# Attentional factorization machine: the joint table filled by DMA behind the first rows, an unrolled gather program, and the linear term moved behind the last scores

## The chip, the cores and the metric

The kernel runs on one core of a Trainium2 chip. The metric is device time in microseconds of that core, as a median of runs; lower is better. Every array is float32 but the indices.

## What is computed

32 fields and a batch of 2048; the indices `x` choose rows of an embedding table of 12,500 rows by 64 and of a column `w1`. All 496 pairs of fields are multiplied, sent through a 64x64 layer with ReLU and scored; the scores weigh the products.

```python
V = emb_v[x]                                  # 32 x 2048 x 64
iu, ju = np.triu_indices(F, k=1)              # 496 pairs
VV = V[iu] * V[ju]
hid = jax.nn.relu(jnp.einsum('pbk,kh->pbh', VV, at_w) + at_b)
score = jnp.einsum('pbh,ho->pbo', hid, at_h)
pooled = jnp.sum(VV * score, axis=0)
logit = pooled @ p + w0 + jnp.sum(w1[x], axis=0)
prob = jax.nn.sigmoid(logit)
```

## The kernel before

The batch is worked off in 32 **fills** of 64 samples. A fill needs 16 gathers (indirect DMAs of 128 rows each, 8 per group `g` of two), issued by GpSimd (POOL) into one of two buffers `rows`. TensorE (PE) transposes the rows into PSUM (`turn`, L509; for fill 0 `first_turn`, L521, in two halves), ScalarE (ACT) copies them to `V` (`keep_v`, L419) and makes two masked copies `pV` (`keep_pv`, L430), and PE makes the Gram matrices of the samples from those (`grams`, L575). VectorE (DVE) multiplies pairs into `X` (L403). A fill has 16 **rounds**: `hidden` (L545) puts `w_sb` times `X` into a slot of `Z`, ACT applies the ReLU into `H` (L490), and after rounds 3, 7, 11 and 15 `scores` (L560) adds two of the eight score steps to `SG`; the last two steps of a fill are done in the next one. Then DVE multiplies scores with the masked Gram matrix (`weigh`, L364) and sums (`sum_pairs`, L370) into `part`. The rows for fill t+1 are turned before round 8 of fill t, and the Gram matrices of fill t+1 made after round 15.

The order on each engine is written out by hand; semaphores join the engines. `over_fills` writes out fill 0 and fill 31 and puts the others into a loop.

Fills 0 and 1 gather 256-byte rows from `emb_v`. For fills 2 to 31 the row and its `w1` come from a **joint table** in DRAM (`table`, 66 numbers per row: w1, 64 embeddings, w1), which the kernel makes itself: SP loads `emb_v` into `raw` and `w1` into `raw_w1` at the start (L221, L222), DVE and ACT copy both into `joined` (`join`, half each), and after the rows of fill 0 have landed (L230) SP stores `joined` and the 212 rows of `tail` into `table` (L231, L234). POOL waits for all three stores (L288) before it gathers fill 2. Before every fill POOL copies the fill's indices to `idx_stage` (L254), waits for that copy, and issues the 16 gathers (L265); fills 4 to 31 are a loop. `w1` of fills 0 and 1 is gathered by 32 gathers of their own at the end of POOL's program (L273); for the other fills ACT copies it out of `rows` (`keep_w1`, L445).

At the end PE runs `linear_term` (L615: 16 products of `w1_all` with a 128-row selector `pick`, each adding to `logit` in a bank of `SG`), then the last two score steps; when DVE has summed the last pairs, PE adds `part` (L627), ACT applies the sigmoid (L495) and SP stores the result.

Of the kernel before, what the change touches and what calls it, by code (L numbers as in the profile page):

```python
# [22 lines left out]

# [6 lines left out]
QUARTERS = 4  # L30
NB = BATCH // QUARTERS
NM = NB // QUARTERS
FILL_M = 4
# [23 lines left out]
TAIL = (VOCAB - MAIN) // TAIL_RUN  # L57
HALF_CHUNKS = ((0, CHUNKS // 2), (CHUNKS // 2, CHUNKS))
# [25 lines left out]
def afm_kernel(nc, r_x, emb_v, at_w, at_b, at_h, p, w0, w1, out):  # L84
# [11 lines left out]
    with ctx:  # L96
# [26 lines left out]
        pick = sb("pick", [128, QUARTERS, 2 * QUARTERS - 1])  # L123
# [4 lines left out]
        idx_stage = [sb(f"idx_stage{i}", [128, QUARTERS, FILL_M], uint32) for i in range(2)]  # L128
        raw = sb("raw", [128, CHUNKS, RUN, EMB])
# [23 lines left out]
        logit = SG[0][0:QUARTERS, :, :].rearrange("a b j -> a (b j)")  # L153
# [4 lines left out]
        idx_staged = sem("idx_staged")  # L158
        raw_loaded = [sem(f"raw_loaded{k}") for k in range(2)]
        tail_loaded = sem("tail_loaded")  # L160
        tail_joined = sem("tail_joined")
        rows_joined = [sem(f"rows_joined{k}") for k in range(2)]
# [47 lines left out]
        def _(sp):  # L210
# [9 lines left out]
            for k, (c0, c1) in enumerate(HALF_CHUNKS):  # L220
                sp.dma_start(raw[:, c0:c1, :, :], chunks(emb_v, c0, c1)).then_inc(raw_loaded[k], 16)  # L221
                sp.dma_start(raw_w1[:, c0:c1, :], w1[0:MAIN, :].rearrange("(c p r) o -> p c (r o)", p=128, r=RUN)[:, c0:c1, :]  # L222
                             ).then_inc(raw_loaded[k], 16)
            sp.dma_start(tail[:, :, 1:1 + EMB], last_rows[0]).then_inc(tail_loaded, 16)
            sp.dma_start(tail_w1[:, :], w1[MAIN:VOCAB, :].rearrange("(p r) o -> p (r o)", r=TAIL_RUN)).then_inc(tail_loaded, 16)
# [6 lines left out]
            sp.wait_ge(tail_loaded, 32)  # L232
            sp.wait_ge(tail_joined, 2)
            sp.dma_start(last_rows[1], tail[:, :, :]).then_inc(table_stored, 16)  # L234
# [5 lines left out]
        def _(pool):  # L240
# [9 lines left out]
            def gather(t, parity, source):  # L250

                stage = idx_stage[parity]
                joint = source is flat
                nc.gpsimd.tensor_copy(stage[:, :, :],  # L254
                                      (joint_idx if joint else idx)[:, :].rearrange("p (a m) -> p a m", a=QUARTERS)[:, :, bass.ds(t * FILL_M, FILL_M)]
                                      ).then_inc(idx_staged, 1)
                pool.wait_ge(idx_staged, t + 1)
                pool.nop(nofuse=True)
                for g in range(2):
                    for m in range(FILL_M):  # L260
                        for half in range(2):
                            at = bass.IndirectOffsetOnAxis(ap=stage[:, 2 * half + g, m:m + 1], axis=0)
                            c0, c1 = (0, ROW) if joint else (EMB_AT[half], EMB_AT[half] + EMB)
                            arrived = rows_gathered[parity] if joint else (first_rows[g], second_rows)[t]
                            pool.indirect_dma_start(out=rows[parity][:, g * FILL_M + m, half, c0:c1], out_offset=None,  # L265
                                                    in_=source, in_offset=at).then_inc(arrived, 16)

            def gather_w1(t):

                for Q in range(QUARTERS):  # L270
                    for n in range(t * FILL_M, (t + 1) * FILL_M):
# [382 lines left out]
```

## Time and profile before

| | us |
|---|---|
| median of 3 runs | 862.23 (859.27 to 862.92) |
| the profiled execution | 859.77 |
| its span, first to last instruction | 858.0 |

| engine | busy us | share of the span |
|---|---|---|
| PE | 797.8 | 93% |
| DVE | 701.8 | 82% |
| ACT | 646.8 | 75% |
| POOL | 597.1 | 70% |

Times inside the trace count from the first instruction. A timeline row gives start, duration, engine, line, operation, what is written and read, how many instructions it merges, and in brackets how long the engine was idle before it and what ended that. A row of the chain of waits gives start, duration and the work. A row of the stretches gives the stretch, its length, the busy time of each engine with its instruction count, the granted share of TensorE's clock, the busy share of the 16 DMA engines, and GB/s.

### The profile page before, as it was taken

Reading aid. Unit: us, or ns where it says so; the run is one execution under the profiler, and the core shown is the slowest. Engines: PE = TensorE matmul, PEld = TensorE weight load, DVE = VectorE, ACT = ScalarE, POOL = GpSimd, SP = SyncE. Lnnn points to the kernel's source line nnn. Section 1 sums busy time; section 2 is a strip of 40 time slices with the busy share of each in tenths; the row PEclk is TensorE's granted clock in tenths of the full one; section 3 lists DMA queues with packets and bytes.
Section 4 is the critical chain, followed back from the end, with each engine's and each line's share of the span. In section 5 each row is a group of like instructions: output and inputs, shape, how many; then the busy total and the mean of one; then the engine's idle time right before and its main releaser. Section 6 shows DMA issues by size and latency. Waiting matters only on the chain.

```text
span 858.0 us, 30622 instructions
## 1 busy us (share of the span) xinstructions
PE 797.8 (93%) x12588; PEld 344.4 (40%) x12588; DVE 701.8 (82%) x1181; ACT 646.8 (75%) x677; POOL 597.1 (70%) x584
## 2 busy tenths in 40 slices
PE   0549899999999999999999999999999999999998
PEld 0124244444444444444344444443444444444443
DVE  4356788888998888898988888998888889988882
ACT  2327677888787788788877787888777887887784
POOL 6725777777677777776777777676777667667770
PEclk9868999999999999999999999999999999999999
DMA  8882635888635834853466358682567543758200
GB/s 177 50 135 27 25 26 24 22 24 24 19 22 24 24 17 23 22 18 24 22 23 24 16 24 23 17 23 20 24 23 24 22 15 24 22 20 24 6 1 2
DMA packets 23310, 24.18 MB, mean 28 GB/s; under 512 B 11832, under 2 KB 11901, under 8 KB 23293
## 3 DMA queue, kind: packets, MB, share of 16 engines
q0 software_dynamic: 17408, 17.07, 54.3%
q1 hardware_dynamic: 5237, 6.82, 2.4%
q8 instruction: 13, 0.21, 0.1%
q10 hardware_dynamic: 648, 0.03, 0.0%
q14 instruction: 4, 0.03, 0.0%
HBM read 20.59 MB, written 3.31 MB: 28 GB/s over the span
## 4 chain that ended last, share of the span: by engine, by line
PE 83%; DMA 6%; POOL 4%; issue 3%; DVE 3%; SPq 0%; ACT 0%; DVEq 0%; POOLq 0%
PE Z L545 49%; PE SG L560 26%; PE SG L575 5%; POOL rows L265 4%; DMA table<-tail 3%; PE Z L509 3%; DVE X L403 3%; DMA rows<-in_L_rec_emb_v_dram,idx_stage 1%; DMA rows<-table,idx_stage 1%; PE SG L615 0%; DMA idx_raw<-in_r_x_dram 0%; DVE part L370 0%; SPq L213 0%; ACT y_sb L495 0%; SPq L231 0%
## 5 line engine op out<-in xcount | busy, mean ns | idle before, releaser
L403 DVE TENSOR_TENSOR X<-V 128x992 f32<-128x992 f32 (+15 forms) x1024 | 636.2, 691 | 51.9 <-PE Z L545 33.7
L490 ACT ACTIVATE H<-Z,bias 128x1024 f32<-128x1024 f32 x512 | 536.7, 1118 | 119.6 <-PE Z L545 116.2
L265 POOL DMA_INDIRECT rows<-table,idx_stage x480 | 492.3, 1026 | 175.5 <-issue 143.4
L545 PE MATMUL Z<-X,w_sb 64*64 64x512 f32 x4096 | 474.7, 601 | 9.0 <-issue 5.7
L560 PE MATMUL SG<-H,score_w 128*32 128x496 f32 (+15 forms) x4096 | 249.9, 383 | 2.3 <-issue 2.3
L545 PEld LDWEIGHTS Z<-X,w_sb 64*64 64x64 f32 x4096 | 153.9, 133 | 242.8 <-issue 237.6
L560 PEld LDWEIGHTS SG<-H,score_w 128*32 128x32 f32 x4096 | 110.1, 110 | 207.3 <-issue 112.2
L430 ACT ACTIVATE pV<-V,pmask 128x1024 f32<-128x1024 f32 x64 | 81.0, 1268 | 0.0
L364 DVE TENSOR_TENSOR prod<-SG,gram 128x496 f32<-128x496 f32 x32 | 21.6, 674 | 72.6 <-PE SG L560 72.6
L419 ACT COPY V<-Z 128x1024 f32<-128x1024 f32 x31 | 31.4, 1012 | 57.2 <-PE Z L509 57.2
L254 POOL COPY idx_stage<-joint_idx 128x16 uint32 (+1 forms) x30 | 37.6, 1255 | 39.2 <-ACT w_all L445 20.6
L575 PE MATMUL SG<-V,pV 128*32 128x32 f32 x4096 | 52.2, 199 | 2.1
L575 PEld LDWEIGHTS SG<-V,pV 128*32 128x32 f32 x4096 | 47.8, 109 | 9.6 <-issue 7.0
L509 PE MATMUL Z<-ident,rows 128*128 128x128 f32 x248 | 34.7, 284 | 13.6 <-DMA rows<-in_L_rec_emb_v_dram,idx_stage 9.4
L265 POOL DMA_INDIRECT rows<-in_L_rec_emb_v_dram,idx_stage x32 | 32.9, 1028 | 10.8 <-issue 9.1
L273 POOL DMA_INDIRECT w_all<-in_L_rec_w_dram,idx x32 | 32.0, 1000 | 9.7 <-issue 9.7
L356 DVE TENSOR_TENSOR gram<-SG,upper 128x496 f32<-128x496 f32 x32 | 21.6, 675 | 20.8 <-PE SG L575 20.6
L509 PEld LDWEIGHTS Z<-ident,rows 128*128 128x128 f32 x248 | 27.2, 143 | 15.8 <-issue 9.6
L521 PE MATMUL SG<-ident,rows 128*128 128x128 f32 x8 | 2.2, 425 | 29.4 <-DMA rows<-in_L_rec_emb_v_dram,idx_stage 29.4
L370 DVE TENSOR_REDUCE part<-prod 128x496 f32 (+1 forms) x32 | 21.0, 657 | 0.0
L521 PEld LDWEIGHTS SG<-ident,rows 128*128 128x128 f32 x8 | 1.4, 207 | 30.3 <-issue 26.0
L445 ACT COPY w_all<-rows 128x8 f32 x60 | 10.1, 237 | 0.0
(43 smaller groups left out, 32.0 us busy)
## 6 DMA issues: line engine op xcount, KB each, us to landing
rows<-table,idx_stage POOLq DMA_INDIRECT x480
table<-joined SPq DMA_DIRECT2D x2, 1584.0 KB
raw<-in_L_rec_emb_v_dram SPq DMA_DIRECT2D x2, 1536.0 KB, 9.9
rows<-in_L_rec_emb_v_dram,idx_stage POOLq DMA_INDIRECT x32, 7.1
w_all<-in_L_rec_w_dram,idx POOLq DMA_INDIRECT x32
idx_raw<-in_r_x_dram SPq DMA_DIRECT2D x4, 64.0 KB, 2.2
table<-tail SPq DMA_DIRECT2D x1, 54.7 KB
tail<-in_L_rec_emb_v_dram SPq DMA_DIRECT2D x1, 53.0 KB
```

The source lines that it names most:

```text
L254: nc.gpsimd.tensor_copy(stage[:, :, :], (joint_idx if joint else idx)[:, :].rearrange("p (a m) -> p a m", a=QUARTERS)[:, :, bass.ds(t * FI ...
L265: pool.indirect_dma_start(out=rows[parity][:, g * FILL_M + m, half, c0:c1], out_offset=None, in_=source, in_offset=at).then_inc(arrived, 16)
L273: pool.indirect_dma_start(out=w1_all[:, Q, n:n + 1], out_offset=None, in_=w1, in_offset=at).then_inc(w1_first, 16)
L356: nc.vector.tensor_tensor(gram[parity][:, :, 1:FIELDS], SG[parity][:, :, 1:FIELDS], upper[:, 1:FIELDS].unsqueeze(1).to_broadcast(shape), A ...
L403: last_one = nc.vector.tensor_tensor(xo, vj, vi.unsqueeze(3).to_broadcast(shape), ALU.mult)
L419: nc.scalar.copy(V[parity][:, :, :], Z[:, slot, :, :].rearrange("p g (b f) -> p (g b) f", f=FIELDS)).then_inc(v_ready, 1)
L430: nc.scalar.activation(pV[:, :, half, :, :], V[parity][:, :, :].rearrange("p b (i c) -> p b c i", c=2), ACT.Copy, scale=pmask[:, half:half ...
L490: nc.scalar.activation(H[:, s % H_SLOTS, :, COLS * g:COLS * g + COLS], Z[:, z_slot(r), :, :], ACT.Relu, bias=bias[:, 0:1]).then_inc(hid_re ...
L509: last = nc.tensor.transpose(Z[:, TURN_SLOT, g, 128 * m:128 * m + 128], embs[:, g * FILL_M + m, 1:1 + 2 * EMB], ident[:, :])
L545: done = nc.tensor.matmul(Z[64 * par:64 * par + 64, z_slot(r), half, :], w_sb[k, :], X[k, s % X_SLOTS, par, COLS * g:COLS * g + COLS], sta ...
L560: last = nc.tensor.matmul(SG[parity][at:at + 32, :, j0:FIELDS], score_w[:, slot, :], hid.rearrange("p (b j) -> p b j", j=nj), start=(s == ...
L575: last = nc.tensor.matmul(SG[parity][at:at + 32, b, :], pV[:, g * GROUP + b, half, :, :].rearrange("p c i -> p (c i)"), V[parity][:, g * G ...
```

## The change

- **Table.** `raw` and the copies of `join` are gone. SP loads all of `w1` first, waits until the rows of fill 0 have landed, then loads the tail and 12 pieces of `emb_v` straight into `joined`, in which a row's 64 numbers stand 66 apart. POOL copies `w1` into `joined` and `tail` (four copies between the gathers of fills 0 and 1). SP then stores the tail, and the halves of `joined` as their loads land.
- **Fill 2 plain.** `PLAIN_FILLS` is 3: fill 2 too is gathered from `emb_v`, and POOL waits for the table before fill 3. `w1` of three fills now needs 48 gathers of its own: one after each of fills 4 to 31, the rest behind fill 31.
- **Unrolled POOL program.** No loop, no `idx_stage`: the gathers read their offsets from `idx` or `joint_idx`.
- **Fill 1's rows later.** PE turns them behind round 15 of fill 0 instead of ahead of round 8; ACT's copies for fill 1 follow fill 0's last ReLU.
- **End.** `linear_term` stands behind the last scores, its 16 products are cut into 32-row pieces on four row tiles, one per quarter, each with a PSUM bank of `Z`, where `logit` now lies. `part` is added in 8 products instead of 2.

```diff
+PLAIN_FILLS = 3
...
-        logit = SG[0][0:QUARTERS, :, :].rearrange("a b j -> a (b j)")
+        logit = Z[0:QUARTERS, 0:2, :, 0:NM].rearrange("a s h m -> a (s h) m")
...
-            for k, (c0, c1) in enumerate(HALF_CHUNKS):
-                sp.dma_start(raw[:, c0:c1, :, :], chunks(emb_v, c0, c1)).then_inc(raw_loaded[k], 16)
...
+            sp.dma_start(raw_w1[:, :, :], w1[0:MAIN, :].rearrange("(c p r) o -> p c (r o)", p=128, r=RUN)).then_inc(w1_loaded, 16)
...
             for g in range(2):
                 sp.wait_ge(first_rows[g], 16 * GATHERS // 2)
+            sp.dma_start(tail[:, :, 1:1 + EMB], last_rows[0]).then_inc(tail_loaded, 16)
             for k, (c0, c1) in enumerate(HALF_CHUNKS):
-                sp.wait_ge(rows_joined[k], 3)
+                for c in range(c0, c1):
+                    sp.dma_start(joined[:, c, :, 1:1 + EMB], chunks(emb_v, c, c + 1)[:, 0, :, :]).then_inc(joined_loaded[k], 16)
+            sp.wait_ge(w1_joined, 4)
+            sp.wait_ge(tail_loaded, 16)
+            sp.dma_start(last_rows[1], tail[:, :, :]).then_inc(table_stored, 16)
+            for k, (c0, c1) in enumerate(HALF_CHUNKS):
+                sp.wait_ge(joined_loaded[k], 16 * (c1 - c0))
                 sp.dma_start(chunks(table, c0, c1), joined[:, c0:c1, :, :]).then_inc(table_stored, 16)
...
-                nc.gpsimd.tensor_copy(stage[:, :, :],
...
+            for half in range(2):
+                nc.gpsimd.memset(rows[0][:, :, half, W1_AT[half]], 0.0).then_inc(w1_cleared, 1)
+            pool.wait_ge(idx_ready, 1)
+            gather(0)
+            pool.wait_ge(w1_loaded, 32)
+            for c in (0, 1 + EMB):
+                nc.gpsimd.tensor_copy(joined[:, :, :, c], raw_w1[:, :, :]).then_inc(w1_joined, 1)
+                nc.gpsimd.tensor_copy(tail[:, :, c], tail_w1[:, :]).then_inc(w1_joined, 1)
+            pool.wait_ge(idx_ready, 2)
+            gather(1)
+            pool.wait_ge(first_turned, 2)
+            gather(2)
+            pool.wait_ge(rows_turned, 1)
+            pool.wait_ge(idx_ready, 4)
+            pool.wait_ge(table_stored, 16 * 3)
+            gather(3)
+            for t in range(4, FILLS):
                 pool.wait_ge(rows_turned, t - 2)
                 pool.wait_ge(w1_kept, 2 * (t - 3))
...
+                gather(t)
+                gather_w1(1)
+            gather_w1(PLAIN_FILLS * GATHERS)
...
+                if first:
+                    keep_v(1, 1)
+                    for half in range(2):
+                        keep_pv(1, 1, half)
...
-                    if r == TURN_BEFORE and not last:
+                    if r == TURN_BEFORE and not first and not last:
...
+                    if first and r == ROUNDS - 1:
+                        pe.wait_ge(hid_ready, ROUNDS - 2)
+                        turn(1, 1)
...
-                for q in range(QUARTERS):
-                    for Q in range(QUARTERS):
-                        nc.tensor.matmul(by_q[:, q, :], pick[:, q, QUARTERS - 1 - Q:2 * QUARTERS - 1 - Q],
...
+                pe.wait_ge(hid_ready, ROUNDS * FILLS)
+                for Q in range(QUARTERS):
+                    for q in range(QUARTERS):
+                        rng = slice(32 * q, 32 * q + 32)
+                        nc.tensor.matmul(logit[:, q, :], pick[rng, QUARTERS - 1 - Q:2 * QUARTERS - 1 - Q],
+                                         w1_all[rng, Q, :], start=(Q == 0), stop=False,
+                                         tile_position=(32 * q, 0), skip_group_check=True)
...
-            linear_term()
             for s in LAST_STEPS:
                 scores(FILLS - 1, (FILLS - 1) % 2, s)
+            linear_term()
```

On SP, from behind the index load to the store of the result (`raw_w` and `tail_w` are `raw_w1` and `tail_w1`), before:

```order
L221 DMA raw<-in_L_rec_emb_v_dram 128x6x512
L222 DMA raw_w<-in_L_rec_w_dram 128x6x8
L221 DMA raw<-in_L_rec_emb_v_dram 128x6x512
L222 DMA raw_w<-in_L_rec_w_dram 128x6x8
L224 DMA tail<-in_L_rec_emb_v_dram 53x4x64
L225 DMA tail_w<-in_L_rec_w_dram 53x4
L231 DMA table<-joined 128x6x528 x2
L234 DMA table<-tail 53x264
```

and now:

```order
L220 DMA raw_w<-in_L_rec_w_dram 128x12x8
L221 DMA tail_w<-in_L_rec_w_dram 53x4
L224 DMA tail<-in_L_rec_emb_v_dram 53x4x64
L227 DMA joined<-in_L_rec_emb_v_dram 128x8x64 x12
L230 DMA table<-tail 53x264
L233 DMA table<-joined 128x6x528 x2
```

The wait for fill 0's rows stood ahead of the stores and now stands ahead of the load of `tail`, so that loads and stores both lie behind it; the two loads of 6x512 contiguous numbers per partition have become 12 of 8 pieces of 64.

On PE, in fill 0, from the first two score steps to the Gram matrices of fill 1, before:

```order
L560 MATMUL SG<-H,score_w 32x16x29 x4
L560 MATMUL SG<-H,score_w 32x16x3 x4
L509 MATMUL Z<-ident,rows 128x128 x8
L545 MATMUL Z<-X,w_sb 64x512 x16
L560 MATMUL SG<-H,score_w 32x16x27 x4
L560 MATMUL SG<-H,score_w 32x16x5 x4
L560 MATMUL SG<-H,score_w 32x16x25 x4
L560 MATMUL SG<-H,score_w 32x16x7 x4
L545 MATMUL Z<-X,w_sb 64x512 x16
```

and now:

```order
L541 MATMUL SG<-H,score_w 32x16x29 x4
L541 MATMUL SG<-H,score_w 32x16x3 x4
L526 MATMUL Z<-X,w_sb 64x512 x16
L541 MATMUL SG<-H,score_w 32x16x27 x4
L541 MATMUL SG<-H,score_w 32x16x5 x4
L541 MATMUL SG<-H,score_w 32x16x25 x4
L541 MATMUL SG<-H,score_w 32x16x7 x4
L526 MATMUL Z<-X,w_sb 64x512 x16
L490 MATMUL Z<-ident,rows 128x128 x8
```

The eight transposes of fill 1's rows have moved past the eight rounds and two score steps that stood behind them.

On PE, the end of the program, before:

```order
L615 MATMUL SG<-w_all,pick 4x128 x16
L560 MATMUL SG<-H,score_w 32x16x19 x4
L560 MATMUL SG<-H,score_w 32x16x13 x4
L560 MATMUL SG<-H,score_w 32x16x17 x4
L560 MATMUL SG<-H,score_w 32x16x15 x4
L627 MATMUL SG<-part,pick_Q 4x496
L627 MATMUL SG<-part,pick_Q 4x16
```

and now:

```order
L541 MATMUL SG<-H,score_w 32x16x19 x4
L541 MATMUL SG<-H,score_w 32x16x13 x4
L541 MATMUL SG<-H,score_w 32x16x17 x4
L541 MATMUL SG<-H,score_w 32x16x15 x4
L599 MATMUL Z<-w_all,pick 4x128 x16
L611 MATMUL Z<-part,pick_Q 4x124 x4
L611 MATMUL Z<-part,pick_Q 4x4 x4
```

The 16 products of the linear term have moved past the last two score steps, behind which DVE's last work is released.

## Rows read from the trace of the kernel before

**Rows 1.** The stretches of the span (columns as above).

```profile
0.00:26.00 26.00, 0.00 (x0) 0.00 (x1) 8.84 (x61) 4.80 (x7) 16.24 (x24) 1.00 0.86 150
94.87:836.00 741.13, 732.54 (x11747) 316.30 (x11751) 645.36 (x1044) 599.87 (x630) 541.38 (x522) 1.00 0.57 21
```

**Rows 2.** The chain of waits, 0 to 100 us, DMA steps alone.

```profile
26.91 10.94 DMA rows<-in_L_rec_emb_v_dram,idx_stage
...
38.98 29.48 DMA table<-tail
...
89.58 5.25 DMA rows<-table,idx_stage
```

**Rows 3.** The timeline of PE, 37 to 95 us.

```profile
37.89 1.07 PE L521 MATMUL SG<-ident,rows 128*128 128x128 f32 x4 [3.39 <-DMA rows<-in_L_rec_emb_v_dram,idx_stage]
...
63.22 1.94 PE L509 MATMUL Z<-ident,rows 128*128 128x128 f32 x8 [9.41 <-DMA rows<-in_L_rec_emb_v_dram,idx_stage]
65.09 5.43 PE L545 MATMUL Z<-X,w_sb 64*64 64x512 f32 x32
...
75.91 1.94 PE L560 MATMUL SG<-H,score_w 128*32 128x368 f32 x32
77.67 1.86 PE L575 MATMUL SG<-V,pV 128*32 128x32 f32 x128
79.68 3.66 PE L545 MATMUL Z<-X,w_sb 64*64 64x512 f32 x32 [0.16 <-issue]
...
94.87 1.09 PE L509 MATMUL Z<-ident,rows 128*128 128x128 f32 x8 [4.17 <-DMA rows<-table,idx_stage]
```

**Rows 4.** The timeline of PE, `turn` of fills 3, 4 and 31.

```profile
121.24 1.09 PE L509 MATMUL Z<-ident,rows 128*128 128x128 f32 x8
146.31 1.09 PE L509 MATMUL Z<-ident,rows 128*128 128x128 f32 x8
...
812.19 1.09 PE L509 MATMUL Z<-ident,rows 128*128 128x128 f32 x8
```

**Rows 5.** The timeline of POOL, gathers of fills 0 and 1 (first, slowest, last).

```profile
5.45 0.31 POOL L254 COPY idx_stage<-idx 128x16 uint32<-128x16 uint32 x1 [3.77 <-DVE idx L310]
6.67 1.21 POOL L265 DMA_INDIRECT rows<-in_L_rec_emb_v_dram,idx_stage  x1 [0.91 <-POOL idx_stage L254]
...
14.43 2.20 POOL L265 DMA_INDIRECT rows<-in_L_rec_emb_v_dram,idx_stage  x1 [0.30 <-issue]
...
26.91 0.94 POOL L265 DMA_INDIRECT rows<-in_L_rec_emb_v_dram,idx_stage  x1 [0.30 <-issue]
...
49.71 0.94 POOL L265 DMA_INDIRECT rows<-in_L_rec_emb_v_dram,idx_stage  x1 [0.30 <-issue]
```

**Rows 6.** The timeline of ACT, copies for fill 1.

```profile
65.20 1.01 ACT L419 COPY V<-Z 128x1024 f32<-128x1024 f32 x1 [15.32 <-PE Z L509]
...
69.86 1.27 ACT L430 ACTIVATE pV<-V,pmask 128x1024 f32<-128x1024 f32 x1
```

**Rows 7.** DMA queues, 18 to 22 us: packets, MB, share of 16 engines.

```profile
q1 hardware_dynamic: 101, 0.03, 2.8%
```

**Rows 8.** DMA queues, 39.5 to 52 us.

```profile
q0 software_dynamic: 189, 0.19, 56.6%
q1 hardware_dynamic: 984, 2.06, 42.1%
```

**Rows 9.** DMA queues, 65.8 to 68.5 us.

```profile
q1 hardware_dynamic: 43, 0.04, 5.3%
```

**Rows 10.** The stretch 96.0 to 99.4 us.

```profile
96.00:99.40 3.40, 3.40 (x20) 1.06 (x24) 1.32 (x2) 2.12 (x2) 2.61 (x3) 0.50 0.42 26
```

**Rows 11.** The chain of waits, 835 us to the end.

```profile
847.95 3.37 PE SG L615 x31
851.31 1.90 PE SG L560 x26
...
853.30 0.69 DVE prod L364
...
854.01 0.68 DVE part L370
```

More of the change, by code:

```diff
@@ new lines, in gather, with gather_w1 @@
+                            pool.indirect_dma_start(out=rows[t % 2][:, g * FILL_M + m, half, c0:c1], out_offset=None,
+                                                    in_=source,
+                                                    in_offset=bass.IndirectOffsetOnAxis(ap=at_rows[:, col:col + 1], axis=0)
+                                                    ).then_inc(arrived, 16)
+            plain_w1 = iter([(Q, n) for n in range(PLAIN_FILLS * FILL_M) for Q in range(QUARTERS)])
+            def gather_w1(k):
+                for Q, n in itertools.islice(plain_w1, k):
+                    at = bass.IndirectOffsetOnAxis(ap=idx[:, Q * NM + n:Q * NM + n + 1], axis=0)
+                    pool.indirect_dma_start(out=w1_all[:, Q, n:n + 1], out_offset=None, in_=w1,
+                                            in_offset=at).then_inc(w1_first, 16)
@@ L412, in _, with keep_v @@
         def _(act):
-            def keep_v(t, parity, slot, first):
+            def keep_v(t, parity):
                 act.wait_ge(rows_turned, t)
-                if not first:
+                if not (isinstance(t, int) and t == 1):
                     act.wait_ge(x_ready, ROUNDS * (t - 1))
                     act.wait_ge(gram_ready, t - 1)
-                nc.scalar.copy(V[parity][:, :, :], Z[:, slot, :, :].rearrange("p g (b f) -> p (g b) f", f=FIELDS)
+                nc.scalar.copy(V[parity][:, :, :], Z[:, TURN_SLOT, :, :].rearrange("p g (b f) -> p (g b) f", f=FIELDS)
                                ).then_inc(v_ready, 1)
@@ L431, in keep_pv @@
                                      ACT.Copy, scale=pmask[:, half:half + 1]).then_inc(pv_ready, 1)
-            def join(k):
-                c0, c1 = HALF_CHUNKS[k]
-                act.wait_ge(raw_loaded[k], 32)
-                for c in (0, 1 + EMB):
-                    nc.scalar.copy(joined[:, c0:c1, :, c], raw_w1[:, c0:c1, :]).then_inc(rows_joined[k], 1)
-                nc.scalar.copy(joined[:, c0:c1, :, 1:1 + EMB], raw[:, c0:c1, :, :]).then_inc(rows_joined[k], 1)
             def keep_w1(t, parity):
@@ L461, in first_keep_v @@
                 nc.scalar.copy(V[0][:, g * GROUP:(g + 1) * GROUP, :], SG[1][:, :, :]).then_inc(first_v, 1)
-            join(1)
-            act.wait_ge(tail_loaded, 32)
-            for c in (0, 1 + EMB):
-                nc.scalar.copy(tail[:, :, c], tail_w1[:, :]).then_inc(tail_joined, 1)
             first_keep_v(0)
@@ L470, in relus @@
                 for r in range(ROUNDS):
-                    if not last:
+                    if not last and not first:
                         if r == 8:
-                            keep_v(t + 1, 1 - parity, TURN_SLOT, first)
+                            keep_v(t + 1, 1 - parity)
                         if r == 10:
                             keep_pv(t + 1, 1 - parity, 0)
-                        if r == 12 and not first:
+                        if r == 12:
                             keep_w1(t + 1, 1 - parity)
@@ L534, in hidden @@
                 pe.wait_ge(x_ready, ROUNDS * t + r + 1)
-                if r == TURN_BEFORE + 2 and not last:
+                if r == TURN_BEFORE + 2 and not first and not last:
                     pe.wait_ge(v_ready, t + 1)
```

89 lines of the change are left out of this document (22 added, 67 removed).

## The prediction

> **What bounds the kernel now.** I read the stretches first. From 94.87 to 836 us PE is busy in 732.5 of 741.1 us [rows 1]: there the end is set by PE's own work, which the change leaves as it is, and nothing that POOL, DVE or ACT save counts. The `turn` of fill 3 starts at 121.24 and that of fill 31 at 812.19 [rows 4], 690.95 us for 28 fills, 24.68 each. What can move is the head, until PE never waits again, and the tail behind its last scores.
>
> The head is read from the chain of waits and from PE's timeline. Three DMA steps carry it [rows 2]: the rows of fill 0 land at 37.85, 10.94 us after their last gather was issued; then the table is stored, from 38.98 to 68.46; then the 16 gathers of fill 2, the last landing at 94.82. PE pays for them in waits: nothing to do before 26 us [rows 1], 3.39 us ahead of the second half of fill 0, 9.41 us ahead of `turn(1)`, 4.17 us ahead of `turn(2)` [rows 3]. So I ask when `turn(3)` starts after the change, against 121.24 before.
>
> **Fill 0's rows.** Without `idx_stage` the first gather loses 0.31 us of copy and a 0.91 us wait [rows 5]. One gather took 2.20 us instead of 0.94 while DVE joined the table; the join is gone, so 1.26 us go too. The last gather starts at 26.91 - 1.22 - 1.26 = 24.4. Its landing is bounded by 5.25 us (fill 2, no load or store beside it) and 10.94 us (with bulk loads before it) [rows 2]: 29.7 to 35.4. The loads now come later, so I take a value near the lower end, 31, some 7 us earlier than before. The two memsets of POOL fall into its 3.77 us wait for the indices [rows 5] and cost nothing; were the indices earlier, they would cost some tenths.
>
> **Fill 0 and fill 1 on PE.** From the second half's transposes to the wait for fill 1's rows went 63.22 - 9.41 - 37.89 = 15.9 us, and the rest of a fill's rounds up to the last score step in it 75.91 - 65.09 = 10.8 us [rows 3]. Now there is no wait between them: 31 + 15.9 + 10.8 = 57.7 for `turn(1)`. Its rows: POOL is free at 25.4, makes four small copies (1 to 1.5 us, bounded by the COPY of 0.31 us each [rows 5], with w1 landed long before) and issues 16 gathers 1.25 us apart (6.67 to 26.91 in 15 steps, less the two long ones [rows 5]): the last starts at 45.8. It lands 5.25 to 13.5 us later (fill 1 before: 49.71 [rows 5] to 63.2 [rows 3]), at 51 to 59. I take 58 for `turn(1)`.
>
> Moving `turn(1)` to the end has a price: nothing of fill 1 is ready when fill 0 ends. Turn 1.1 (as at 94.87), `V` 1.01, two `pV` of 1.27 [rows 6], Gram matrices 1.86 [rows 3], one after the other, are 6.5 us, and only the second pair of score steps covers some of it; the first round of fill 1 starts at 64.5. From there to `turn(2)` PE needs 94.87 - 4.17 - 79.68 = 11.0 us [rows 3]: 75.5. Fill 2's gathers follow fill 1's without waiting, the last at 65.8, landed at 71 to 79. I take `turn(2)` at 77 and, a fill of 24.7 later, `turn(3)` **due at 101.7**.
>
> **The table.** This is the term that decides. SP starts after 31 us. The 12 loads are 12 x 1024 pieces of 256 bytes, 768 per DMA engine. The trace has the same kind of piece once: `tail`, 53 partitions of four such rows, loaded beside the gathers. In 4 us 101 packets passed [rows 7], 25 per us. That they passed on one engine is my reading of `tail`'s store: once the other stores were done its packets took 5.3% of 16 engines [rows 9], 0.85 of one, one after the other. At 25 per us and engine, 768 take 31 us; `joined` is full at about 63. The bounds: alone, 2.8% x 16 x 4 us / 101 = 17.7 ns a piece, 768 of them 13.6 us; at the worst the stretching that the stores suffered beside the gathers. A store packet took 42.1% x 16 x 12.5 us / 984 = 86 ns [rows 8], 1536 of them on 16 engines 8.2 us, and yet the stores took 29.48 us [rows 2], 3.6 times as much; 3.6 x 13.6 = 49 us. Then the stores: 8.2 us alone, 29.5 beside gathers. The first half is queued while loads still run, the tail now goes ahead of the halves, and gathering stops when fill 2 has landed (about 77), so I take 17 us behind 63: the table is **stored at 80**; bounds 31 + 13.6 + 8.2 = 53 and 31 + 49 + 29.5 = 110.
>
> Beside this stands a rule that speaks against the change. The Trainium skill, "DMA: Bandwidth & Descriptors", Specifications, asks for at least 512 B per transfer for line rate; its section "Why small descriptors are slow" gives 27% overhead for 256 B. The trace agrees in direction and is harsher: 17.7 ns for 256 B against 86 ns for 2112 B is 1.7 times the time per byte. By the page's 27% (an estimate) a piece would cost 1.27 / 1.7 of what I put, the loads 23 us instead of 31, the table would be stored at 72, and the sum would be that of the first rival, 839; the row decides.
>
> From the table to the turn: before, 68.46 to 94.82 [rows 2], 26.4 us, less the 1.2 us of staging: 25.2. So fill 3 lands at 80 + 25.2 = 105.2, 3.5 us behind 101.7, and that is `turn(3)`: 121.24 - 105.2 = **16.0 us gained**. The wait may cost more than itself. After the wait of 4.17 us before, PE ran 3.4 us at a granted clock of 0.50 [rows 10], its 1.2 GHz level, and that fill took 121.24 - 94.87 = 26.4 us, 1.7 more than the mean. I charge these 1.7: **14.3** remain.
>
> **From fill 4 on.** POOL issues 17 gathers instead of 16 and a copy: 17 x 1.25 = 21.3 us against 24.68, hidden. `w1` of fills 0 to 2 is 48 gathers, 28 of them spread, 20 or so at the end: 25 us that begin about when fill 31's rows are gathered, more than a fill ahead of need, under PE's last fill and a half; without that cover they would cost up to 25 us. The unrolled program costs nothing as POOL is not waited for.
>
> **The tail.** The chain runs last scores, weigh (0.69), sum (0.68), last product [rows 11]. Ahead of the last score step stood 3.37 us of linear term. Moved behind it, the linear term runs beside DVE's 1.4 us. Cut into four row tiles it takes a quarter, 0.85 us, if the tiles run at once (as PE's 64x64 products in four tiles do: 16 rounds fit in a fill of 24.68), and the four products of `part` take about the 0.99 us they took; that ends some tenths after DVE. Gain 3.4, bounded by 0.4 (tiles one after the other: 3.37 + 0.99 - 1.4 = 3.0 lost again).
>
> **Sum.** 14.3 + 3.4 = 17.7 us. Against the profiled execution's 859.77 that is 842.1; that execution lies 2.5 us under the median, and I carry the gain to the median: 862.23 - 17.7 = 844.5, **845**.
>
> **Rivals.**
> - *The table is hidden* (stored by 76): `turn(3)` at 101.7, no wait and no slow clock: 19.5 + 3.4 = 22.9, 839. For it: loads alone need 13.6 us, and POOL's first 48 gathers leave the engines free at times. Against: rows 8, both queues filled the engines.
> - *Slower: the small pieces are late.* Beside gathers an engine passes a few packets per gather packet; near the slow bound the table is stored at 105 to 110, `turn(3)` comes at 130 to 135, 9 to 14 later, 1.7 for the clock: 862 + 11 to 16 - 3.4, about 872. It decides from a table at about 98 on (98 + 25.2 + 1.7 - 121.24 = 3.7, what the tail gives). For it: the 512 B rule above points this way, and the slowest engine's rate counts, not the mean. Against: rows 7.
> - *The gathers become the bound.* With 16 per fill they fit in 24.68, 1.54 us each; if they need that, 17 need 26.2 and PE waits 1.5 us in each of 27 fills: 40 us, 885. Against: the DMA share is 0.57 in the steady stretch [rows 1].
> - *The linear term does not overlap* (the part of the change that may not do what it says): 3.0 us lost, 848.
>
> **Chances.** Forecast 0.55, hidden table 0.20, late table 0.09, gathers the bound 0.04, no overlap 0.07; 0.05 lie between the forecast and the late table, near no change. A measurement here tells about 0.5% (4.3 us) from no change. Faster 0.55 + 0.20 + 0.07 = 0.82 and a little of the rest, 0.83; same 0.05; slower 0.12. The range takes in the hidden table with 2 us to spare, and late tables up to 97: 837 to 862. The forecast's own range is 839 to 851 (table from 76 to 85).
>
> **What would show it.** Right: fill 0 landed near 31; a short wait of PE ahead of `turn(3)` ended by fill 3's rows; the last table store at 76 to 85; no wait from then on; the linear term within 1 us beside `weigh`. Wrong: `turn(3)` off 105 by more than 5; fill 0's last gather landing over 8 us after its issue; PE waits in the middle fills; a store end past 98.

## The result, and the profile after

The changed kernel takes 866.72 us (median of 24 runs, 864.39 to 871.27), the kernel before 862.74 beside it (24 runs). The ratio is 1.0048, with a 95% interval of 1.0034 to 1.0062: slower by half a per cent, where 845 us and a range up to 862 were forecast. The profiled execution took 866.71 us with a span of 864.9, against 859.77 and 858.0 before.

The landmarks are the turns, as in [rows 4]. PE's timeline of the changed kernel (start, duration, engine, line, operation, tiles, count, and in brackets the idle time before it and what ended it):

```profile
57.95 1.94 PE L490 MATMUL Z<-ident,rows 128*128 128x128 f32 x8 [5.14 <-DMA rows<-in_L_rec_emb_v_dram,idx]
63.43 1.17 PE L556 MATMUL SG<-V,pV 128*32 128x32 f32 x93 [0.45 <-ACT pV L418]
72.25 0.75 PE L556 MATMUL SG<-V,pV 128*32 128x32 f32 x35 [7.65 <-issue]
85.01 2.51 PE L526 MATMUL Z<-X,w_sb 64*64 64x512 f32 x13 [2.33 <-issue]
90.41 1.09 PE L490 MATMUL Z<-ident,rows 128*128 128x128 f32 x8
...
123.52 1.94 PE L490 MATMUL Z<-ident,rows 128*128 128x128 f32 x8 [8.36 <-DMA rows<-table,joint_idx]
150.33 1.09 PE L490 MATMUL Z<-ident,rows 128*128 128x128 f32 x8
822.41 1.09 PE L490 MATMUL Z<-ident,rows 128*128 128x128 f32 x8
```

The rows with L490 are the turns of fills 1, 2, 3, 4 and 31. Set beside those of before they split the loss:

| stretch | before | after | difference |
|---|---|---|---|
| start to `turn(3)` | 121.24 | 123.52 | +2.28 |
| `turn(3)` to `turn(4)` | 25.07 | 26.81 | +1.74 |
| `turn(4)` to `turn(31)` | 665.88 | 672.08 | +6.20 |
| `turn(31)` to the end of the span | 45.81 | 42.49 | -3.32 |

The sum is +6.90 us, the difference of the spans. So nothing was gained in the head, 6.2 us were lost in middle fills that were thought untouched, and the tail gave about what was put.

The head is read from the chain of waits of the changed kernel (start, duration, work). It answers to [rows 2]:

```profile
25.77 4.51 DMA rows<-in_L_rec_emb_v_dram,idx
...
31.19 4.13 SPq L227
...
58.68 10.16 SPq L227
...
82.01 5.44 DMA joined<-in_L_rec_emb_v_dram
87.45 0.02 issue
87.47 10.26 DMA table<-joined
97.73 0.02 issue
```

Fill 0 has landed at 30.28, as forecast. Then SP's queue needs from 31.19 to 87.45 to get `joined` loaded: SP itself is held while it issues (one of the 12 loads took 10.16 us). The stores take 10.26, and the table stands at 97.73, where 68.46 was before and 80 forecast.

The middle is read by taking one line's instructions in the stretch from `turn(4)` to `turn(31)` (stretch, its length, PE and PEld busy with counts, granted clock, DMA share, GB/s). The Gram matrices before (L575), then after (L556):

```profile
146.31:812.19 665.88, 43.29 (x3456) 40.01 (x3456) 1.00 0.60 21
```

```profile
150.33:822.41 672.08, 48.58 (x3456) 43.50 (x3456) 1.00 0.57 21
```

The same 3456 products are busy 5.3 us longer, at full clock. Their groups on the two pages (before, after) show what ends the idle time too:

```profile
L575 PE MATMUL SG<-V,pV 128*32 128x32 f32 x4096 | 52.2, 199 | 2.1
```

```profile
L556 PE MATMUL SG<-V,pV 128*32 128x32 f32 x4096 | 57.4, 201 | 11.3 <-issue 7.7
```

The 11.3 us of idle time are mostly the one stall of 7.65 us above: PE stops in the middle of fill 1's 128 products and waits for nothing that the profile shows. The only thing that arrives for it there is a packet of instructions. The DMA queues of 64.6 to 72 us (packets, MB, share of 16 engines):

```profile
q0 software_dynamic: 149, 0.15, 68.6%
q1 hardware_dynamic: 1276, 0.32, 19.7%
q8 instruction: 1, 0.02, 0.8%
```

Gathers (q0) and table loads (q1) hold the engines, and one packet of the instruction queue q8 lands in this time, before 71 us.

The tail, from the chain of waits after, answers to [rows 11]:

```profile
855.70 3.59 PE SG L541 x64
859.28 0.98 PE Z L599 x32
860.27 2.05 PE Z L611 x16
862.32 0.02 issue
862.34 0.68 ACT y_sb L476
```

The linear term (L599) takes 0.98 us on four row tiles instead of 3.37.

### The profile page after: what moved, and what is told of

The parts are those of the page before. It is cut to its first block, busy times and chain, and to the rows that moved or that the text cites. A ratio compares the mean times of both kernels' runs of the same rounds, so it can differ in the third digit from the quotient of the medians.

```text
span 864.9 us, 30490 instructions
## 1 busy us (share of the span) xinstructions
PE 804.5 (93%) x12600; PEld 348.4 (40%) x12600; DVE 699.2 (81%) x1175; ACT 642.8 (74%) x672; POOL 589.9 (68%) x574
## 3 DMA queue, kind: packets, MB, share of 16 engines
q0 software_dynamic: 17920, 17.08, 53.3%
## 4 chain that ended last, share of the span: by engine, by line
PE 84%; SPq 6%; POOL 4%; DMA 3%; issue 2%; ACT 0%; DVE 0%; POOLq 0%
PE Z L526 49%; PE SG L541 26%; SPq L227 6%; PE SG L556 5%; POOL rows L259 4%; PE Z L490 4%; DMA table<-joined 1%; DMA joined<-in_L_rec_emb_v_dram 1%; DMA rows<-in_L_rec_emb_v_dram,idx 1%; DMA rows<-table,joint_idx 0%; DMA idx_raw<-in_r_x_dram 0%; PE Z L611 0%; SPq L213 0%; PE Z L599 0%; SPq L224 0%
## 5 line engine op out<-in xcount | busy, mean ns | idle before, releaser
L259 POOL DMA_INDIRECT rows<-table,joint_idx x464 | 494.3, 1065 | 205.4 <-issue 135.1
L556 PE MATMUL SG<-V,pV 128*32 128x32 f32 x4096 | 57.4, 201 | 11.3 <-issue 7.7
L259 POOL DMA_INDIRECT rows<-in_L_rec_emb_v_dram,idx x48 | 47.4, 988 | 18.2 <-issue 14.2
L556 PEld LDWEIGHTS SG<-V,pV 128*32 128x32 f32 x4096 | 51.5, 110 | 20.6 <-issue 17.1
L270 POOL DMA_INDIRECT w_all<-in_L_rec_w_dram,idx x48 | 46.5, 969 | 14.6 <-issue 14.6
L490 PE MATMUL Z<-ident,rows 128*128 128x128 f32 x248 | 35.6, 289 | 13.5 <-DMA rows<-table,joint_idx 8.4
L490 PEld LDWEIGHTS Z<-ident,rows 128*128 128x128 f32 x248 | 28.0, 146 | 16.3 <-issue 14.5
```

The source lines that it names most:

```text
L259: pool.indirect_dma_start(out=rows[t % 2][:, g * FILL_M + m, half, c0:c1], out_offset=None, in_=source, in_offset=bass.IndirectOffsetOnAxi ...
L270: pool.indirect_dma_start(out=w1_all[:, Q, n:n + 1], out_offset=None, in_=w1, in_offset=at).then_inc(w1_first, 16)
L490: last = nc.tensor.transpose(Z[:, TURN_SLOT, g, 128 * m:128 * m + 128], embs[:, g * FILL_M + m, 1:1 + 2 * EMB], ident[:, :])
L556: last = nc.tensor.matmul(SG[parity][at:at + 32, b, :], pV[:, g * GROUP + b, half, :, :].rearrange("p c i -> p (c i)"), V[parity][:, g * G ...
```

## The experiments

The letters are those of the expectations. **A**: the table is late because of how it is loaded, in 256-byte pieces behind fill 0, and loading it otherwise or earlier mends it. **B**: its bytes, 6.3 MB beside the gathers, take that long in any shape and place. **S**: gathers and table share the 16 DMA engines, so that the table comes late whenever fill 2 is gathered beside it. **P**, **U** and **W** are on the middle fills: where PE's instructions lie, the unrolled program of POOL, or the 17th gather per fill (**G**: the last two together). Runs of one batch share a chip and the runs of the kernel before. The profiles of the kernel before and of its close relatives (b1 to b5) put `turn(3)` between 116.97 and 121.24, so a head's 4 us are not read as an effect.

### e1_small_early: the 12 loads ahead of the wait for fill 0's rows

```diff
-            for g in range(2):
-                sp.wait_ge(first_rows[g], 16 * GATHERS // 2)
             sp.dma_start(tail[:, :, 1:1 + EMB], last_rows[0]).then_inc(tail_loaded, 16)
...
+            for g in range(2):
+                sp.wait_ge(first_rows[g], 16 * GATHERS // 2)
             sp.wait_ge(w1_joined, 4)
```

> Edit: SP issues the tail and the 12 loads of 256-byte pieces at the start, ahead of the wait for fill 0's rows; all else as in the changed kernel. Theory A (the pieces: a 256-byte piece waits its turn beside gather packets, so 768 per engine beside 32 gathers take 56 us, and PE's instruction pages wait with them): with only fill 0's gathers beside them, and none until 8 us, the loads are done by 25 us, fill 0's rows land some 5 us later than in the changed kernel (35 instead of 30), the table is stored by 65, PE has no stall in the Gram matrices of fill 1, turn(3) starts near 106 instead of 123.5, and the time is about 850. Theory B (the bytes: 6.3 MB beside the gathers take that long in any shape and place): the stores still take 30 us behind fill 0's rows, but the loads cost fill 0 the time that they took behind it, rows of fill 0 past 50, time 865 or more.

Measured: 866.30 us, ratio 1.0084 (1.005 to 1.0119). From its POOL and PE timelines:

```profile
91.45 0.94 POOL L259 DMA_INDIRECT rows<-table,joint_idx  x1 [21.94 <-DMA table<-joined]
85.41 0.75 PE L556 MATMUL SG<-V,pV 128*32 128x32 f32 x35 [12.47 <-issue]
98.54 1.09 PE L490 MATMUL Z<-ident,rows 128*128 128x128 f32 x8
123.87 1.09 PE L490 MATMUL Z<-ident,rows 128*128 128x128 f32 x8
```

The first gather from the table waits until 91.45, only 1 to 7 us earlier than in the changed kernel (98.51 in its profile, 92.54 in its repeat e4 below, on the chip of this run), though the loads began 26 us earlier. SP had issued the loads by 38.5 and the stores by 51.9: here it is the stores that take long beside the gathers. `turn(1)` moved back from 57.95 to 65.64. PE stalled 12.47 us in the same Gram matrices; `turn(3)` came at 123.87 with no wait for its rows. Theory A misses by far. B has the time, but not the path: fill 0's rows landed at 36.6, not past 50.

### e2_big_late: 2 KB pieces into a contiguous tile

The copy from `raw` into `joined` is left out; the table's embeddings are zeros.

```diff
-                    sp.dma_start(joined[:, c, :, 1:1 + EMB], chunks(emb_v, c, c + 1)[:, 0, :, :]).then_inc(joined_loaded[k], 16)
+                    sp.dma_start(raw[:, c, :, :], chunks(emb_v, c, c + 1)[:, 0, :, :]).then_inc(joined_loaded[k], 16)
...
+            nc.vector.memset(joined[:, :, :, :], 0.0).then_inc(w1_joined, 1)
```

> Edit: the 12 loads stay in their place behind fill 0's rows, but go to a contiguous tile, in pieces of 2048 bytes on both sides; the copy from there into the joined tile is left out, so the table holds zeros for the embeddings (the output differs; bytes, queues and waits are those of the changed kernel). Theory A (small pieces): the loads take 10 to 20 us instead of 56, the table is stored at 65 to 75, the stalls of 7.65 and 2.33 us in fill 1 are gone, turn(2) near 78 and turn(3) near 103, time 843 to 848. Theory B (bytes): the loads end past 75, the table past 90, turn(3) past 115, time 860 or more.

Measured: 857.75 us, ratio 0.999 (0.9966 to 1.0015). From SP's, POOL's and PE's timelines:

```profile
30.50 15.91 SPq L228 DMA_DIRECT2D raw<-in_L_rec_emb_v_dram  x12
90.19 4.41 POOL L260 DMA_INDIRECT rows<-table,joint_idx  x1 [21.05 <-DMA table<-joined]
76.77 0.75 PE L559 MATMUL SG<-V,pV 128*32 128x32 f32 x35 [9.95 <-issue]
117.83 1.07 PE L493 MATMUL Z<-ident,rows 128*128 128x128 f32 x8 [1.50 <-DMA rows<-table,joint_idx]
```

SP issues the 12 loads in 15.91 us instead of 52.63, and yet the first gather from the table waits until 90.19, against 92.54 to 98.51: the pieces' size makes 2 to 8 us of the table's lateness, not the bulk of it. `turn(3)` at 117.83 is hardly earlier than the 118.12 of e4, on the same chip. But PE waits 1.50 us ahead of it instead of 6.67, `turn(4)` comes 2.3 us earlier (142.90 against 145.22), and the total is no longer above before. A's times miss here too; of B's, the table past 90 and `turn(3)` past 115 came out, the 860 us did not.

### e3_raw_early: the loads at the start and joined by DVE and ACT as before, all else as after

```diff
+            for k, (c0, c1) in enumerate(HALF_CHUNKS):
+                sp.dma_start(raw[:, c0:c1, :, :], chunks(emb_v, c0, c1)).then_inc(raw_loaded[k], 16)
...
-            for k, (c0, c1) in enumerate(HALF_CHUNKS):
-                for c in range(c0, c1):
-                    sp.dma_start(joined[:, c, :, 1:1 + EMB], chunks(emb_v, c, c + 1)[:, 0, :, :]).then_inc(joined_loaded[k], 16)
```

> Edit: the table's rows are loaded at the start in pieces of 2048 bytes and joined by DVE and ACT as in the kernel before; fill 2 plain, the unrolled POOL program, turn(1) behind round 15 and the end as in the changed kernel. Theory A: fill 0's rows land at 33 to 38, the table is stored by 68, no PE stall in fill 1, turn(2) near 82, turn(3) 106 to 108, time 849 to 852 with the changed kernel's middle fills (24.89 us each), 843 to 846 with those of the kernel before (24.66). If a part other than the table's loads made the head slow (fill 2 plain, turn(1) late), turn(3) stays past 115 and the time past 858.

Measured: 865.04 us, ratio 1.0093 (1.0059 to 1.0127). The stores are issued at 39 us, as before the change, but POOL's wait for them ends at 86.39, not 68.5. `turn(3)` comes without a wait:

```profile
122.59 1.09 PE L501 MATMUL Z<-ident,rows 128*128 128x128 f32 x8
```

The queues of its stretch from 39 to 86, and of the kernel before from 39 to 68.5:

```profile
q0 software_dynamic: 880, 0.89, 65.4%
q1 hardware_dynamic: 1622, 3.30, 18.0%
```

```profile
q0 software_dynamic: 393, 0.39, 44.9%
q1 hardware_dynamic: 1622, 3.30, 28.7%
```

The same 1622 packets cost the engines the same, 0.180 x 47 x 16 / 1622 = 83 ns each here and 0.287 x 29.5 x 16 / 1622 = 84 ns before. They wait: the plain gathers of fills 1 and 2 hold the engines for 65% of the stretch. The table is 6 to 12 us earlier than in the changed kernel, and `turn(3)` is no earlier for it, since PE itself is late: `turn(1)` comes at 67.13 and `turn(2)` at 96.69, behind stalls of 3.22 and 6.92 us. This is the second branch of the expectation: something other than the way of the loads made the head slow.

### e4_pe_shift64: 64 empty instructions at the head of PE's program

```diff
+            for _ in range(64):
+                pe.nop(nofuse=True)
```

> Edit: 64 empty instructions at the start of PE's program, where PE waits for fill 0's rows in any case; all else as in the changed kernel. The question is why a middle fill takes 24.89 us in the changed kernel and 24.66 before, all of it in the Gram matrices (2.09 us against 1.90). Theory P (where PE's instructions lie decides how fast 256 short instructions in a row are fetched): the Gram matrices' mean changes by over 0.1 us either way, and the time by 3 us or more. Theory G (the traffic of 17 gathers and POOL's longer program): the mean stays at 2.05 to 2.15, the time at 865 to 868.

Measured: 860.81 us, ratio 1.0025 (1.0006 to 1.0045). The empty instructions left nothing in the trace, and PE stalled behind the same instruction as without them (5.75 us). So this is a repeat of the changed kernel, beside e1 to e3; it tells nothing of theory P. Its time misses the 865 to 868 of G, but its middle fills, 24.85 us, are as long as in the first profile.

### a3_fill2_behind: fill 2 gathered from the table, behind it

```diff
-PLAIN_FILLS = 3
+PLAIN_FILLS = 2
...
-            gather(2)
-            pool.wait_ge(rows_turned, 1)
             pool.wait_ge(idx_ready, 4)
             pool.wait_ge(table_stored, 16 * 3)
+            gather(2)
+            pool.wait_ge(rows_turned, 1)
```

> Edit: the changed kernel with two plain fills instead of three: fill 2 is gathered from the table, behind its stores; loads of 256-byte pieces behind fill 0's rows as in the change. Theory S (gathers starve every other queue: a store or load packet passes only between gather packets, so the table is done only when the gathers pause): the pause after fill 1's rows (about 57 us) lets loads and stores through, the table is stored at 75 to 80 instead of 97.7, the stall of PE in the Gram matrices of fill 1 shrinks below 5 us; fill 2 then lands near 103, turn(2) follows it, turn(3) near 129, time about 870. Theory A (the small pieces are slow by themselves): the table is stored past 90 all the same, turn(3) past 143, time past 885.

Measured: 870.46 us, ratio 1.0135 (1.0084 to 1.0185). From its SP, POOL and PE timelines:

```profile
30.40 27.56 SPq L227 DMA_DIRECT2D joined<-in_L_rec_emb_v_dram  x12
73.01 1.02 POOL L259 DMA_INDIRECT rows<-table,joint_idx  x1 [25.09 <-DMA table<-joined]
62.79 1.30 PE L556 MATMUL SG<-V,pV 128*32 128x32 f32 x128 [0.20 <-ACT pV L418]
102.75 1.97 PE L490 MATMUL Z<-ident,rows 128*128 128x128 f32 x8 [27.50 <-DMA rows<-table,joint_idx]
129.27 1.09 PE L490 MATMUL Z<-ident,rows 128*128 128x128 f32 x8
```

With 16 gathers fewer in its way the same table, by the same small loads, is there at 73.0 instead of 93.3 (a4 below, which has the changed kernel's head, on the same chip) to 98.5. The Gram matrices of fill 1 run without a stall. The kernel is slower all the same, because fill 2 now comes behind the table. Theory S gave these times (the table came 2 us earlier than it said); both the table's lateness and the stall come from fill 2's gathers beside the table's transfers.

### n1_no_table: the changed kernel without the table

Loads and stores of the table and the wait for it are left out; fills 3 to 31 are gathered from `emb_v`, and their `w1` counts as zero.

```diff
-            sp.dma_start(tail[:, :, 1:1 + EMB], last_rows[0]).then_inc(tail_loaded, 16)
...
-                source, at_rows = (flat, joint_idx) if joint else (emb_v, idx)
+                source, at_rows, joint = emb_v, idx, False
...
-            pool.wait_ge(table_stored, 16 * 3)
```

> Edit: the changed kernel with the table's loads and stores and the wait for them left out; fills 3 to 31 are gathered from the embeddings too, and the linear term of these fills is left out (their w1 counts as zero). Gathers, turns, the 17th gather and the end as in the changed kernel. Theory S (in the head the DMA engines have to carry the gathers and the table together, and PE's instruction pages wait behind both): without the table's 6.3 MB no stall of PE in fill 1 is over 3 us, turn(2) at 76 to 80, turn(3) at 101 to 105 instead of 123.5, which is what PE needs by the prediction's sum, middle fills still 24.85 to 24.95, time about 20 us under the changed kernel, 843 to 847. Rival (PE's own head is too slow: late turn, cold instruction pages, half clock): turn(2) past 85 and turn(3) past 110 without any table.

Measured: 850.72 us, ratio 0.9914 (0.9884 to 0.9945). Its PE timeline:

```profile
52.88 1.06 PE L479 MATMUL Z<-ident,rows 128*128 128x128 f32 x8 [1.91 <-DMA rows<-in_L_rec_emb_v_dram,idx]
57.46 1.20 PE L545 MATMUL SG<-V,pV 128*32 128x32 f32 x93 [1.65 <-ACT pV L407]
58.95 0.51 PE L545 MATMUL SG<-V,pV 128*32 128x32 f32 x35 [0.30 <-issue]
76.99 1.48 PE L479 MATMUL Z<-ident,rows 128*128 128x128 f32 x8 [4.36 <-DMA rows<-in_L_rec_emb_v_dram,idx]
103.30 1.09 PE L479 MATMUL Z<-ident,rows 128*128 128x128 f32 x8
```

`turn(2)` at 77 and `turn(3)` at 103.3 are near what the prediction had put for PE (77 and 101.7), but not by its path: `turn(1)` comes at 52.88, 5 us early, and PE then waits 4.36 us for fill 2's rows. The stall ahead of the last 35 products is 0.30 us. So the table's traffic beside the gathers costs 15 to 20 us at `turn(3)` (118.12 in e4, 123.52 in the first profile). The profiled execution, 844.98 us, is the fastest of n1; the median misses the 843 to 847 expected. Its queues from 33 to 67 us, where only gathers run, and those of the changed kernel from 33 to 80:

```profile
q0 software_dynamic: 791, 0.82, 82.5%
```

```profile
q0 software_dynamic: 923, 0.94, 67.4%
q1 hardware_dynamic: 9493, 2.39, 22.6%
```

This is the view that would have settled the forecast. A gather is 32 packets (17,920 for the 560 gathers of the changed kernel). Alone, 25 gathers keep the 16 engines 82.5% busy for 34 us: 1.1 us of all engines per gather, while POOL issues one every 1.25 us. For a table beside them less than a fifth of the engines is left.

### b2_unrolled and a4_w1_at_end: the middle fills

b2 is the kernel before with POOL's program unrolled and without `idx_stage`:

```diff
-            with pool.Fori(4, FILLS - 1, 2) as t:
-                refill(t, 0)
-                refill(t + 1, 1)
+            for t in range(4, FILLS):
+                pool.wait_ge(rows_turned, t - 2)
+                pool.wait_ge(w1_kept, 2 * (t - 3))
+                gather(t)
```

> Edit: the kernel before with POOL's program unrolled and without the copies of indices; 16 gathers per fill, table, turns and end as before. The question is the middle fills, 24.66 us before and 24.85 to 24.93 in the changed kernel and four variants of it, all of the difference in the Gram matrices. Theory U (POOL's unrolled program brings it): middle fills 24.85 or more here, time 5 us over the kernel before, less 1 to 2 us that the head gains by earlier gathers. Theory W (the 17th gather per fill) and theory P (PE's program ahead of the loop, changed by the late turn of fill 1): 24.66 as before, time 1 to 2 us below the kernel before.

a4 is the changed kernel with all 48 `w1` gathers behind fill 31:

```diff
                 gather(t)
-                gather_w1(1)
             gather_w1(PLAIN_FILLS * GATHERS)
```

> Edit: the changed kernel with all 48 gathers of w1 behind fill 31 instead of 28 of them spread, so a middle fill has 16 gathers. Theory W (the 17th gather lengthens the middle fills): middle fills at 24.66 and Gram matrices at 1.90 us. Theories U and P: 24.85 or more. Either way the end waits for the w1 gathers, 5 to 15 us, so the time (870 to 880) says nothing; the middle fills do.

b2: 859.82 us, ratio 1.0017 (0.9986 to 1.0048). a4: 864.73, ratio 1.0054 (1.003 to 1.0078). Their Gram matrices from `turn(4)` to `turn(31)`, as shown above for before and after:

```profile
145.63:811.17 665.54, 43.12 (x3456) 40.09 (x3456) 1.00 0.56 21
```

```profile
146.24:810.80 664.56, 42.86 (x3456) 39.37 (x3456) 1.00 0.54 22
```

Unrolled with 16 gathers a fill is 24.65 us long, with the 17th 24.89, without it again 24.61. So U falls and W holds: the 17th gather costs 0.23 us in each of 27 fills. P falls too, since a4's program for PE is that of the changed kernel. The other profiles agree: 24.85 to 24.93 us in all seven with a 17th gather, 24.61 to 24.74 in all seven without. a4's total gains nothing, because its end waits 7.21 us for `w1`.

### b1_end_alone, b3_end_unrolled, b4_late_turn, b5_end_again: single parts on the kernel before

b1 has the new end alone:

```diff
-            linear_term()
             for s in LAST_STEPS:
                 scores(FILLS - 1, (FILLS - 1) % 2, s)
+            linear_term()
...
-                        nc.tensor.matmul(by_q[:, q, :], pick[:, q, QUARTERS - 1 - Q:2 * QUARTERS - 1 - Q],
+                        nc.tensor.matmul(logit[:, q, :], pick[rng, QUARTERS - 1 - Q:2 * QUARTERS - 1 - Q],
```

> Edit: the kernel before with the new end alone (linear term on four row tiles behind the last scores, logit in the banks of Z, eight products for the pair sums); head, gathers and table as before. Theory: the end gains 3.3 us by itself as it did in the changed kernel (42.5 instead of 45.8 us from the turn of fill 31 to the end), nothing else moves: ratio 0.996. Rival: the end's gain there came from the w1 gathers being done earlier; then 45 us or more stay.

b4 has the late turn of fill 1 alone:

```diff
-                    if r == TURN_BEFORE and not last:
+                    if r == TURN_BEFORE and not first and not last:
...
+                    if first and r == ROUNDS - 1:
+                        pe.wait_ge(hid_ready, ROUNDS - 2)
+                        turn(1, 1)
```

> Edit: the kernel before with the late turn alone: fill 1's rows are turned behind round 15 of fill 0 and ACT copies them after the last ReLU. Theory S (the head is set by what the DMA engines carry): turn(1) moves to about 65 and PE finishes fill 0 in the former wait of 9.4 us, but turn(2) still follows fill 2's rows at 93 to 96, turn(3) at 120 to 123, ratio 0.998 to 1.002. Rival (the copies and Gram matrices of fill 1, now one after the other, push fill 1 out): turn(2) past 97, ratio 1.003 or more.

b3 is the edits of b1 and b2 together:

> Edit: the kernel before with the new end and with the unrolled POOL program (16 gathers per fill, no copies of indices), nothing else of the change. Theory: the end's gain stays (the end alone gave a ratio of 0.9948), the unrolled program adds nothing that can be measured (1.0017 alone): ratio 0.993 to 0.997, middle fills 24.65 to 24.70.

b5 is b1 once more, in another batch:

> Edit: none against the kernel before with the new end alone; it is timed once more, since with the unrolled program on top (1.0006) the gain of 0.9948 was not seen. Theory: the end's 2.7 us are real, ratio 0.994 to 0.998, and the unrolled program gives them back in fills 2 and 3. Rival: 0.9948 was partly a fast head by chance; ratio 0.998 to 1.001.

| run | us | ratio to before | 95% |
|---|---|---|---|
| b1_end_alone | 854.94 | 0.9948 | 0.9924 to 0.9972 |
| b5_end_again | 855.00 | 0.9962 | 0.994 to 0.9985 |
| b4_late_turn | 857.83 | 0.9998 | 0.9976 to 1.0021 |
| b3_end_unrolled | 856.93 | 1.0006 | 0.9983 to 1.0029 |

Of the versions that compute the whole result the end alone is the fastest, 0.4 to 0.5% under the kernel before, where the changed kernel lies 0.5% above; its stretch from `turn(31)` to the end is 43.09 and 43.05 us instead of 45.81, 2.7 less. The late turn brings nothing by itself: with a table as before, PE then waits 11.15 us at `turn(2)` instead of 4.17 (its turns came 2 us earlier than S said). The unrolled program does not add to the end's gain and may take it back: from `turn(2)` to `turn(3)` b3 needs 27.5 us and b2 27.3, b1 26.3, b5 24.7 and the kernel before 26.4. Why was not settled.

## Why the prediction was wrong

**Right.** Fill 0 landed at 30.3 (31 forecast). `turn(1)` came at 57.95 (58), but by luck: PE was ready at 52.8, 5 us ahead of the sum's 57.7, and waited 5.14 us for fill 1's rows. From the table to `turn(3)` 25.2 us were put: 97.73 + 25.2 = 122.9, measured 123.52. The slow clock behind that wait was put at 1.7 us; the fill took 26.81, 1.9 more than the 24.89 of the later ones. The tail gained 3.3 (3.4): the linear term takes 0.98 us beside DVE, so the rival that it would not overlap fell. The number is nearer than its terms: the products of `part` take 2.05 us where 0.99 were put, and the end alone (b1, b5) gains 2.7; where the other 0.6 come from was not followed.

**The failing step is the rate of the loads**, "At 25 per us and engine, 768 take 31 us". They took 56. The price of a piece was right: 0.226 x 47 x 16 / 9493 = 17.9 ns, against 17.7. What was wrong is the share of the engines that a load gets. From 33 to 80 us 9493 pieces passed, 12.6 per us and engine. The 25 came from four microseconds on what was taken to be one engine [rows 7], and had to stand for the whole load on all of them. The gathers of n1 leave 17.5% of an engine; at 17.9 ns a piece that is 9.8 per us. The stores fare alike: in e1 to e3, where the loads were done earlier, the table still came at 86 to 91 us. The forecast never asked what the engines carry in sum. In the changed kernel, from the first gather to the table (DMA queues of 5.8 to 97.8 us):

```profile
q0 software_dynamic: 1536, 1.58, 52.1%
q1 hardware_dynamic: 14315, 6.50, 25.3%
```

The 48 gathers of fills 0 to 2 hold all engines for 47.9 us, 1.0 us each, the loads and stores for 23.3 us: 71 us of 92. A table at 80 would have left them 3 us of idle time, and from 6 to 31 us alone, while the loads wait for fill 0's rows, the gathers keep them only 57.2% busy. Moving transfers about inside that sum buys nothing that the gathers don't pay for. This account by sums is argued, and it holds at these prices only (a gather's price varies, as the last section shows); the parts of it, a3 (gathers away), n1 (table away) and e3 (stores stretched), are shown.

**Too high:** the stores, 10.3 us measured where 17 were put. By then no gather ran.

**`turn(2)` at 77** came at 90.41. No term was there for PE's own instructions: 7.65 and 2.33 us of stalls, and behind the first of them a granted clock of 0.80 in the mean from 72.25 to 90.41, between the levels of 1.2 and 2.4 GHz, where n1 has 1.00 from its `turn(1)` to its `turn(2)`. It cost nothing in this kernel, as fill 3 came later still: PE waited 8.36 us for it. In e1 and e3 it decided: table at 91.45 and 86.39, no wait for rows at `turn(3)`, and yet 123.87 and 122.59: what the table gained there, PE lost to later rows of fill 1 and to stalls.

**"17 x 1.25 = 21.3 us against 24.68, hidden"** failed in a weak form of the rival "the gathers become the bound". PE never waits for rows in the middle, but each fill is 0.23 us longer: 6.2 us, the largest single loss. Hidden under PE's work is not free for PE's work.

**The late table** was the rival that came true, at its own threshold: 97.73 us against "about 98". It was to be slower from there, and was given a chance of 0.09. What spoke against it was the same window that gave the rate. Up to `turn(4)` the change lost 4.0 us, which the tail's 3.3 nearly paid for, as the rival had it ("what the tail gives"); by this rival's own sum the time would have stayed near 862, at the edge of the range, and it was the 6.2 us of the middle fills that carried it out. Of the 24.6 us between forecast and profile (17.7 put as gain, 6.9 lost) 18.3 lie ahead of `turn(4)` and 6.2 behind it. How much of the 4.0 us is real stays open: the repeat e4 has `turn(4)` at 145.22, inside the 142.02 to 146.31 of the kernel before and its relatives.

**The rule on small transfers** that the prediction took from the Trainium skill, "DMA: Bandwidth & Descriptors", is tried by e2: big pieces bring the table 2 to 8 us forward, and don't change the picture. The prediction's comparison with it set a load beside a store. Loads of 2 KB in the trace of before cost 96 ns (5 to 9 us: 663 packets, 99.4% of 16 engines), so a 256-byte piece costs 1.5 times as much per byte, not 1.7. And the 27% in the Trainium skill's section "Why small descriptors are slow" are 3 of 11 cycles, a factor of 1.38 and not 1.27. With both put right the rule gives loads of 29 us (an estimate from that page's figure), which is the forecast again and not the first rival.

**Open.** What in an extra gather lengthens the Gram matrices (it is not the engines' busy share: n1, with a DMA share of 0.46, has them as long as after with 0.57, 48.67 us, and before has them short at 0.60); why the unrolled program seems to cost between fills 2 and 3; and what sets a gather's price.

## What to carry to other kernels

Before transfers are moved, add up what all DMA engines must carry until the point that matters, the gathers' engine time included: a move inside a sum that already fills the stretch gains nothing. A transfer's price per packet and the share of the engines that it gets are two numbers; take the second from a stretch as long as the transfer, over all engines, with the same company. Test each part of a compound change alone: here three parts were tried alone on the kernel before, one of them paid, and the kernel with that one alone is the fastest.

## What the runs showed of the hardware that was not expected

- A gather of 128 rows, some 32 KB, holds all 16 DMA engines for about 1 us in the head (1.0 in the changed kernel, 1.1 in n1), and this is no fixed price: fill 3's gathers, with no load or store beside them, took 0.42 us each (98 to 124 us of the changed kernel: 534 packets, 27.2% busy), those of 200 to 790 us 0.81 (13,001 packets, 55.7%).
- Instruction packets come over the same engines. Beside gathers and table loads PE stood still for 7.65 us (after), 12.47 (e1), 9.95 (e2) and 6.92 (e3) in the same 128 products; without the table 0.30 at that place, and with the gathers paused (a3) not at all. That a packet of q8 ends the stall is read from its time alone, but in every one of them: in the seven profiles whose products break off there, PE goes on 1.3 to 1.5 us after such a packet of 16 KB has ended (after: 70.73 and 72.25).
- One more gather per fill, awaited by nobody in PE's loop, lengthens a run of 128 short products by 0.2 us.
